# A GRU, attention and expert kernel on eight cores: later loads, and a last weight chunk taken gate by gate

## The chip, the cores and the metric

The kernel runs on all 8 cores of one Trainium2 chip, four to a die. Each core works alone: two cores share a batch element and compute the same recurrence and attention for it, then each its own half of the expert stage. The metric is the device time of the slowest core, in microseconds (us). TensorE's clock is granted by the chip at one of two levels, 2.4 GHz (1.00 in the rows) or 1.2 GHz (0.50).

## The reference

For each of 4 batch elements with 512 tokens of width 512:

- a GRU over the 512 tokens, one step after the other: `gi = x @ W_ih + b_ih`, `gh = h @ W_hh + b_hh`, `r = sigmoid(i_r + h_r)`, `z = sigmoid(i_z + h_z)`, `n = tanh(i_n + r * h_n)`, `h = (1 - z) * n + z * h`. Both weights are 512 x 1536, float32;
- latent attention with 16 heads on the states (causal), added to `x`;
- a mix over 8 token blocks and a layer norm;
- an expert stage: three 2048 x 512 weights rounded to -1, 0 or 1 times the mean of their absolute values, `silu(up) * gate`, then down; added to `x`.

## The kernel before

**The stages.** A preamble loads and splits the GRU's weights and computes its input part for the first 128 tokens. Then comes a loop of 512 steps, written out instruction by instruction (nothing branches), in which all else is hidden that can be: `between(t)` on each engine holds the side work of step t. After the last step come the rest of the attention and the expert stage.

**The preamble.** SyncE issues the loads in the order of its program, on one hardware queue: the first tokens (L330), the state weights `w_hh` in four chunks of 768 KB (`load_whh`, L333) and the input weights `w_ih` in four chunks of 768 KB (`load_wih`, L336), with four small constants between them (L341), then the other tokens (L348, 768 KB), the weights of the attention's latents (L349 and L351), seven tables, a second copy of the tokens (L355, 1 MB) and the first of the mix's weights (L359). GpSimd loads the expert weights for their means into two buffers `raw` of 256 KB, on a queue of its own (L1279), the first two at once. Both queues feed the same 16 DMA engines.

ScalarE and VectorE split each `w_hh` chunk into float16 high and low parts (L759, L980, L763). TensorE multiplies each `w_ih` chunk c with the first 128 tokens (L691), for gates r, z and n in this order, 12 products of 128x128 a chunk, which the trace shows as 24 instructions; the bank of a gate is complete after chunk 3. ScalarE keeps r's bank (L940), VectorE z's and n's (L985), into `gate_in`. Then ScalarE puts n's column 0 (L796) and those of r and z (L800), and TensorE starts on step 0.

**A step.** TensorE multiplies the state with the weights of r and z (L427, L434) and then of n (L442, L445); VectorE turns and adds (L999 to L1002, L993), ScalarE applies tanh (L774 to L778), VectorE scans (L1007) and forms the new state (L1013, L1015, L1018), and ScalarE writes it into the history (L791, signalled on `h_kept`). L1013 runs once a step and serves here as the step's mark. A step needs the one before, so every delay of any step moves all that follows.

**The side work that the change touches.** Steps 2 to 73: the input part of tokens 128 to 511, half of one 128x128 product sum a step (`gate_input`, L392; `keep_gate_input`, L769). `ABS_STEP` is 2: at steps 2, 4, ..., 96 ScalarE adds up one piece of the absolute expert weights (L805), and GpSimd then loads the next but one. From step 76 on the head weights are folded, three steps a head (`FOLD_STEP`, L891 and L899 on ScalarE). `LIMIT_STEP` (100) and the steps of the rounding to -1, 0 and 1 follow from `ABS_STEP`. Latent weights are split from step 15, the mix's weights from step 33; the other tables are first needed after step 128.

## Time and profile before

| | |
|---|---|
| median of 3 runs | 1563.33 us (1561.55 to 1565.58) |
| profiled execution | 1564.23 us, span of its slowest core (core 3) 1562.7 us |
| spans of the 8 cores | 1551.6 to 1562.7 us |
| busy shares, core 3 | TensorE 94%, VectorE 68%, ScalarE 49% |
| moved over the whole span | 67.8 MB, 43 GB/s on average |
| moved in the first of 40 slices (39 us) | 283 GB/s, DMA engines over 80% busy |

Times in rows are counted from a core's first instruction. A busy TensorE counts as busy while its products stand in its pipeline, so 94% doesn't mean that it sets the pace; in a loop of dependent steps what counts is how long a step takes. "idle before <-releaser" in brackets says what an engine waited for; "issue" is a wait for nothing that semaphores show.

### The profile page before, as it was taken

To read this page: it belongs to the slowest core of one execution; us is meant where nothing else is said; L and a number is where in the kernel's file an instruction comes from. 1 tells how busy PE (TensorE), PEld (TensorE's weight loads), DVE (VectorE), ACT (ScalarE), POOL (GpSimd) and SP (SyncE) were. 2 spreads that over 40 slices of the span, in tenths; PEclk is the share of its full clock that TensorE was granted. 3 is DMA by queue.
4 is the path that set the end of the run, shared out by engine and by line. 5 is a ranking of instruction groups with operands and counts; after the bars stand their busy time and mean duration, and the time that the engine had idled before them with its cause. 6 is when DMAs were issued, how large, how long until landed. Compare 5 with 4: busy or idle time off the path is not lost. (4 is left out here: it accounts for less than half of the span.)

```text
span 1562.7 us, 88965 instructions; the slowest of 8 cores (1551.6 to 1562.7 us)
## 1 busy us (share of the span) xinstructions
PE 1474.9 (94%) x38599; PEld 1150.3 (74%) x38599; DVE 1061.0 (68%) x5542; ACT 758.3 (49%) x4211; POOL 85.4 (5%) x159
## 2 busy tenths in 40 slices
PE   5999999999999999999999999999999999999998
PEld 4677777676778877777777777777777776777777
DVE  3466656778777767777777877776667666666543
ACT  4466666655445544444444444444444444444322
POOL 0000010000100000101110110000000000000000
PEclk9699999999999999999999999999999999999989
DMA  8112233422100001111111111000000000000400
GB/s 283 49 57 65 75 95 106 136 76 68 44 14 4 4 7 31 44 45 41 37 39 39 38 51 34 31 4 4 4 4 4 4 4 4 4 4 10 157 1 14
DMA packets 20935, 67.80 MB, mean 43 GB/s; under 512 B 4928, under 2 KB 7744, under 8 KB 20032
## 3 DMA queue, kind: packets, MB, share of 16 engines
q0 software_dynamic: 9984, 31.47, 6.7%
q1 hardware_dynamic: 10560, 30.65, 6.2%
q8 instruction: 302, 4.95, 1.3%
q14 instruction: 89, 0.73, 0.2%
HBM read 55.29 MB, written 6.82 MB: 40 GB/s over the span
## 5 line engine op out<-in xcount | busy, mean ns | idle before, releaser
L442 PEld LDWEIGHTS bank<-h_parts,late 128*128 128x128 f16 x8192 | 433.6, 96 | 117.2 <-issue 108.0
L442 PE MATMUL bank<-h_parts,late 128*128 128x2 f16 x8192 | 478.7, 165 | 0.4
L445 PE MATMUL bank<-h_parts,late 128*128 128x4 f16 x8192 | 472.1, 165 | 1.3 <-issue 1.3
L445 PEld LDWEIGHTS bank<-h_parts,late 128*128 128x128 f16 x8192 | 439.0, 96 | 1.4 <-issue 1.4
L774 ACT ACTIVATE n_coef<-pre 128x4 f32<-128x4 f32 x512 | 107.4, 210 | 556.7 <-DVE pre L993 556.7
L427 PE MATMUL bank<-late,h_parts 128*2 128x256 f16 x8192 | 316.1, 273 | 58.7 <-DVE h_parts L1013 51.9
L999 DVE STREAM_TRANSPOSE turn<-bank 128x128 f32<-128x128 f32 x512 | 161.9, 316 | 231.2 <-PE bank L434 227.0
L434 PE MATMUL bank<-late,h_parts 128*2 128x256 f16 x8192 | 317.8, 274 | 0.0
L427 PEld LDWEIGHTS bank<-late,h_parts 128*2 128x2 f16 x8192 | 150.5, 81 | 195.7 <-DVE h_parts L1013 168.2
L434 PEld LDWEIGHTS bank<-late,h_parts 128*2 128x2 f16 x8192 | 195.6, 84 | 32.5 <-DVE h_parts L1018 0.5
L1013 DVE TENSOR_TENSOR_SCAN h_parts<-h_coef,bank 128x32 f16<-128x32 f32 x512 | 112.7, 220 | 127.8 <-ACT bank L778 127.8
L993 DVE TENSOR_REDUCE pre<-turn 128x4 f32<-128x12 f32 x1024 | 160.2, 156 | 18.9
L776 ACT ACTIVATE h_coef<-pre 128x4 f32<-128x4 f32 x512 | 107.3, 210 | 75.0
L787 ACT ACTIVATE bank<-h_full 128x8 f32<-128x8 f32 x511 | 90.9, 178 | 66.5 <-DVE h_full L1015 61.8
L1002 DVE STREAM_TRANSPOSE turn<-bank 128x64 f32<-128x64 f32 x512 | 122.7, 240 | 0.0
L791 ACT ACTIVATE hist<-h_parts 128x8 f16<-128x8 f16 x512 | 120.3, 235 | 0.7 <-DVE h_parts L1018 0.7
L1007 DVE TENSOR_TENSOR_SCAN n_sum<-n_coef,bank 128x24 f32<-128x24 f32 x512 | 104.3, 204 | 4.8 <-PE bank L445 2.2
L1000 DVE STREAM_TRANSPOSE turn<-bank 128x64 f32<-128x64 f32 x512 | 105.9, 207 | 0.0
L800 ACT ACTIVATE turn<-late 128x8 f32<-128x8 f32 x512 | 103.2, 202 | 0.0
L1018 DVE TENSOR_TENSOR h_parts<-h_full,h_parts 128x4 f16<-128x4 f32 x512 | 91.0, 178 | 17.5
L1015 DVE TENSOR_TENSOR_SCAN h_full<-h_coef,bank 128x32 f32<-128x32 f32 x512 | 99.4, 194 | 0.2
L778 ACT ACTIVATE bank<-n_sum 128x8 f32<-128x8 f32 x512 | 93.2, 182 | 2.9 <-DVE n_sum L1007 2.1
(180 smaller groups left out, 1731.0 us busy)
## 6 DMA issues: line engine op xcount, KB each, us to landing
raw<-in_ffn POOLq DMA_DIRECT2D x96, 256.0 KB, 3.3
fold_in<-in_fold SPq DMA_DIRECT2D x16, 576.0 KB, 3.9
late<-tern_scratch SPq DMA_DIRECT2D x3, 2048.0 KB, 16.7
wqk_mem<-in_w_hh SPq DMA_DIRECT2D x4, 768.0 KB, 12.3
wvo_mem<-in_w_ih SPq DMA_DIRECT2D x4, 768.0 KB, 16.2
tern_scratch<-abs_out POOLq DMA_DIRECT2D x24, 128.0 KB, 2.4
tern_scratch<-tern_piece POOLq DMA_DIRECT2D x24, 128.0 KB, 2.2
w_rope_in<-in_w_rope SPq DMA_DIRECT2D x8, 192.0 KB, 4.5
```

Source lines behind the costliest of these rows:

```text
L427: pe.matmul(rz_bank[32 * j:32 * j + 2, 0:2 * P], h_parts[:, c, 6:8], w_low[:, c, j * 2 * P:j * 2 * P + 2 * P], start=(c == 0), stop=False, ...
L434: mm = pe.matmul(rz_bank[32 * j:32 * j + 2, 0:2 * P], h_parts[:, c, 4:6], w_high[:, c, j * 2 * P:j * 2 * P + 2 * P], start=False, stop=(c ...
L442: pe.matmul(n_terms[:, m, 1:5:2], w_low[:, c, RZ + m * P:RZ + m * P + P], h_parts[:, c, 6:7].to_broadcast([P, 2]), start=(m == 0 and c == ...
L445: mm = pe.matmul(n_terms[:, m, 1:5].rearrange("p (i s) -> p i s", i=2), w_high[:, c, RZ + m * P:RZ + m * P + P], h_parts[:, c, 4:6].unsque ...
L774: act.activation(n_coef[:, :, 3], pre[:, 0], ACT.Tanh, scale=0.5 / UP).then_inc(r_and_s, 1)
L776: act.activation(h_coef[:, :, 2], pre[:, 1], ACT.Tanh, scale=-0.5 / UP).then_inc(z_gate, 1)
L791: act.activation(hist[:, :, :, t].rearrange("p s c -> p c s"), h_parts[:, :, 4:6], ACT.Copy).then_inc(h_kept, 1)
L993: dve.tensor_reduce(pre[:, i], turn_sums[i], AX_X, ALU.add).then_inc(signal, 1)
L999: dve.transpose(turn[:, 0, :, 1:33], rz_bank[:, 0:P]).then_inc(turned, 1)
L1000: dve.transpose(turn[:, 1, 0:C // 2, 1:33], rz_bank[:, P:P + HALF_P]).then_inc(turned, 1)
L1002: dve.transpose(turn[:, 1, C // 2:, 1:33], rz_bank[:, P + HALF_P:2 * P]).then_inc(turned, 1)
L1013: dve.tensor_tensor_scan(flat(h_parts[:]), flat(h_coef[:]), n_bank[:, 8 * C:16 * C], 0.0, ALU.mult, ALU.add).then_inc(h_done, 1)
```

## The change

It packs three of the small constants into one array, `first`, and takes the fourth (`ident`) to the late tables; it issues `first` after chunk 2 of `w_ih`. Chunk 3 of `w_ih` is loaded in three parts, one a gate, each with its own semaphore, and TensorE waits for each before that gate's products. The tokens 128 to 511 are loaded in three parts: the first after the weights, the others after steps 16 and 22. Loads now wait on `h_kept` (the number of steps done): the first two pieces of expert weights for 2 and 5, the latents' weights for 5 and 11, and the tables and the mix's weights for 27, the tables one at a time behind the mix's. `ABS_STEP` becomes 8. VectorE splits all four `w_hh` chunks before it touches the constants, and keeps n's first 16 columns first (`FIRST_COLS`), then the other 112.

```diff
-    in_bias = sb("in_bias", [P, GC])
-    state_bias = sb("state_bias", [P, GC])
-    h0 = sb("h0", [P, C])
+    first_mem = sb("first_mem", [P, 2 * GC + C])
+    in_bias, state_bias, h0 = first_mem[:, 0:GC], first_mem[:, GC:2 * GC], first_mem[:, 2 * GC:]
...
+    FIRST_COLS = 16
...
-    ABS_STEP = 2
+    ABS_STEP = 8
...
             load_whh(0)
             load_wih(0)
-            for dst, src in ((ident, "ident"), (in_bias, "in_bias"), (state_bias, "state_bias"), (h0, "h0")):
-                sp.dma_start(dst[:], a[src]).then_inc(ld_const, 16)
             load_whh(1)
             load_whh(2)
             load_wih(1)
             load_whh(3)
             load_wih(2)
-            load_wih(3)
-            sp.dma_start(x_t[:, :, P:], a["x_t"][:, :, P:]).then_inc(ld_x[1], 16)
+            sp.dma_start(first_mem[:], a["first"]).then_inc(ld_const, 16)
+            for g in range(GATES):
+                cols = slice(g * D, g * D + D)
+                sp.dma_start(w_ih[:, C - 1, cols], a["w_ih"][:, C - 1, cols]).then_inc(ld_wih_last[g], 16)
+            def load_x(tile):
+                cols = slice(tile * P, tile * P + P)
+                sp.dma_start(x_t[:, :, cols], a["x_t"][:, :, cols]).then_inc(ld_x[tile], 16)
+            load_x(1)
+            sp.wait_ge(h_kept, 5)
             sp.dma_start(qa_raw, a["w_qa"]).then_inc(ld_lat_w[0], 16)
+            sp.wait_ge(h_kept, 11)
             sp.wait_ge(w_split[2], C)
             sp.dma_start(kva_raw, a["w_kva"]).then_inc(ld_lat_w[1], 16)
-            for dst, src in ((rope, "rope"), (rope_q, "rope_q"), (dup, "dup"),
-                             (ident_bf, "ident_bf"), (causal, "causal"), (ln_q, "ln_q"), (ln_kv, "ln_kv"),
-                             (x1_t, "x_t")):
-                sp.dma_start(dst[:], a[src]).then_inc(ld_att, 16)
+            sp.wait_ge(h_kept, 16)
+            load_x(2)
+            sp.wait_ge(h_kept, 22)
+            load_x(3)
+            sp.wait_ge(h_kept, 27)
+            late_loads = [(ident, "ident"), (rope, "rope"), (rope_q, "rope_q"), (dup, "dup"), (ident_bf, "ident_bf"),
+                          (causal, "causal"), (ln_q, "ln_q"), (ln_kv, "ln_kv"), (x1_t, "x_t")]
             for i in range(2 * C):
                 if i > 0:
                     sp.wait_ge(mix_out, 2 * i)
                 sp.dma_start(mix_in, a[("wk_t", "wo_t")[i // C]][:, i % C]).then_inc(ld_mix, 16)
+                for dst, src in late_loads[i:i + 1] if i < 2 * C - 1 else late_loads[i:]:
+                    sp.dma_start(dst[:], a[src]).then_inc(ld_att, 16)
...
             for c in range(C):
-                pe.wait_ge(ld_wih[c], 16)
                 for g, out in enumerate((q_bank, y_bank, s_bank)):
+                    if c == C - 1:
+                        pe.wait_ge(ld_wih_last[g], 16)
+                    elif g == 0:
+                        pe.wait_ge(ld_wih[c], 16)
...
-            pe.wait_ge(ld_x[1], 16)
...
-            split_rest(0)
+            for c in range(C):
+                split_rest(c)
             dve.wait_ge(ld_const, 16 * N_CONST)
...
-            for g, out in ((1, y_bank), (2, s_bank)):
-                dve.wait_ge(gi_mm, g + 1)
-                kept = keep_first_inputs(g, out)
-            kept.then_inc(gi_first, 1)
+            dve.wait_ge(gi_mm, 2)
+            keep_first_inputs(1, y_bank, 0, P)
+            dve.wait_ge(gi_mm, 3)
+            keep_first_inputs(2, s_bank, 0, FIRST_COLS).then_inc(gi_first, 1)
+            keep_first_inputs(2, s_bank, FIRST_COLS, P).then_inc(gi_rest, 1)
...
             for i in range(NPIECE):
-                if i >= 2:
+                if i < 2:
+                    pool.wait_ge(h_kept, 3 * i + 2)
+                else:
                     pool.wait_ge(abs_done, i - 1)
                 load_raw(i, i)
```

TensorE's `gate_input` also waits for its tile of tokens and, once, for `gi_rest`, and ScalarE's `put_n` waits for `gi_rest` at step 16.

## Rows read from the trace of the kernel before

**Rows 1.** Spans and mean granted clock of four of the cores.
```profile
core 0: 1558.7 us, clock 0.991
...
core 3: 1562.7 us, clock 0.986
core 4: 1557.3 us, clock 0.993
...
core 6: 1551.6 us, clock 0.997
```

**Rows 2.** Instructions of L1013, core 3 and core 4: count, durations, first and last start.
```profile
L1013 DVE TENSOR_TENSOR_SCAN h_parts<-h_coef,bank x512: 219/220/222, 35.0 to 1443.1; 128x32 f16<-128x32 f32 x171
...
L1013 DVE TENSOR_TENSOR_SCAN h_parts<-h_coef,bank x512: 219/220/222, 38.4 to 1438.0; 128x32 f16<-128x32 f32 x171
```

**Rows 3.** Timeline, core 4, end of preamble: start, us, engine, line, [idle before].
```profile
14.77 5.36 PE L691 MATMUL bank<-x_t,wvo_mem 128*128 128x128 f32 x24 [14.77 <-DMA wvo_mem<-in_w_ih]
23.91 5.49 PE L691 MATMUL bank<-x_t,wvo_mem 128*128 128x128 f32 x24 [3.78 <-DMA wvo_mem<-in_w_ih]
29.89 5.73 PE L691 MATMUL bank<-x_t,wvo_mem 128*128 128x128 f32 x48 [0.49 <-DMA wvo_mem<-in_w_ih]
...
36.38 0.18 ACT L796 ACTIVATE bank<-late 128x4 f32<-128x4 f32 x1 [1.24 <-DVE late L985]
...
34.84 1.51 DVE L985 SCALAR_TENSOR_TENSOR late<-bank,in_bias 128x512 f32<-128x512 f32 x2 [4.46 <-PE bank L691]
37.08 0.32 DVE L999 STREAM_TRANSPOSE turn<-bank 128x128 f32<-128x128 f32 x1 [0.73 <-PE bank L434]
```

**Rows 4.** The loads of `w_ih` chunks 2 and 3, core 4: issue times, time to landing.
```profile
L336 SPq DMA_DIRECT2D wvo_mem<-in_w_ih x2: 993/1015/1037, 9.0 to 10.0; - x2
...
DMA to landing us min/median/max: 20.8/21.3/21.8
```

**Rows 5.** DMA of core 4, 0 to 14 us: queue share of 16 engines; one issue.
```profile
q0 software_dynamic: 160, 0.52, 19.6%
...
ident<-in_ident SPq DMA_DIRECT2D x1, 64.0 KB, 8.7
```

**Rows 6.** Core 4 by windows: us, busy (count) by engine, PEclk, DMA share, GB/s.
```profile
25.00:30.00 5.00, 4.51 (x22) 4.21 (x21) 2.22 (x2) 3.27 (x3) 0.00 (x0) 0.50 0.97 309
```

**Rows 7.** Timeline of core 3 in step 3, TensorE and VectorE.
```profile
42.25 0.16 PE L442 MATMUL bank<-h_parts,late 128*128 128x2 f16 x1
43.72 0.18 PE L445 MATMUL bank<-h_parts,late 128*128 128x4 f16 x1 [1.31 <-issue]
...
44.44 0.20 DVE L1007 TENSOR_TENSOR_SCAN n_sum<-n_coef,bank 128x24 f32<-128x24 f32 x1 [1.47 <-PE bank L445]
```

**Rows 8.** Core 3 by windows, columns as in rows 6.
```profile
36.00:40.00 4.00, 3.79 (x117) 3.06 (x106) 2.40 (x15) 1.39 (x8) 0.00 (x0) 1.00 0.90 283
...
46.00:70.00 24.00, 24.00 (x446) 17.04 (x439) 9.97 (x58) 9.45 (x52) 1.61 (x3) 0.50 0.12 35
70.00:74.00 4.00, 3.57 (x93) 2.84 (x93) 2.44 (x15) 2.77 (x17) 0.54 (x1) 1.00 0.23 56
```

**Rows 9.** DMA of core 3, 36 to 44 us: instruction queues.
```profile
q14 instruction: 2, 0.02, 1.0%
q8 instruction: 1, 0.02, 0.8%
```

**Rows 10.** Timeline, marks of steps 4 and 5 on core 3.
```profile
47.84 0.22 DVE L1013 TENSOR_TENSOR_SCAN h_parts<-h_coef,bank 128x32 f16<-128x32 f32 x1 [0.25 <-ACT bank L778]
...
51.65 0.22 DVE L1013 TENSOR_TENSOR_SCAN h_parts<-h_coef,bank 128x32 f16<-128x32 f32 x1 [0.25 <-ACT bank L778]
```

**Rows 11.** Core 0: TensorE's stall in step 86, window after, marks of 85 and 88.
```profile
269.42 0.18 PE L445 MATMUL bank<-h_parts,late 128*128 128x4 f16 x1 [1.02 <-issue]
...
270.00:277.00 7.00, 7.00 (x116) 4.50 (x113) 2.95 (x14) 2.79 (x15) 0.54 (x1) 0.53 0.41 126
...
266.92 0.22 DVE L1013 TENSOR_TENSOR_SCAN h_parts<-h_coef,bank 128x32 f16<-128x32 f32 x1 [0.25 <-ACT bank L778]
...
278.58 0.22 DVE L1013 TENSOR_TENSOR_SCAN h_parts<-h_coef,bank 128x32 f16<-128x32 f32 x1 [0.25 <-ACT bank L778]
```

**Rows 12.** Timeline, core 6: marks of steps 81 to 85.
```profile
255.60 0.22 DVE L1013 TENSOR_TENSOR_SCAN h_parts<-h_coef,bank 128x32 f16<-128x32 f32 x1 [0.25 <-ACT bank L778]
258.30 0.22 DVE L1013 TENSOR_TENSOR_SCAN h_parts<-h_coef,bank 128x32 f16<-128x32 f32 x1 [0.25 <-ACT bank L778]
261.06 0.22 DVE L1013 TENSOR_TENSOR_SCAN h_parts<-h_coef,bank 128x32 f16<-128x32 f32 x1 [0.25 <-ACT bank L778]
263.76 0.22 DVE L1013 TENSOR_TENSOR_SCAN h_parts<-h_coef,bank 128x32 f16<-128x32 f32 x1 [0.25 <-ACT bank L778]
266.63 0.22 DVE L1013 TENSOR_TENSOR_SCAN h_parts<-h_coef,bank 128x32 f16<-128x32 f32 x1 [0.25 <-ACT bank L778]
```

More of the change, by code:

```diff
@@ L234, in recurrence_and_attention @@
     ld_whh = [sem(f"ld_whh{c}") for c in range(C)]
-    ld_wih = [sem(f"ld_wih{c}") for c in range(C)]
-    ld_x = [sem("ld_x_first"), sem("ld_x_rest")]
+    ld_wih = [sem(f"ld_wih{c}") for c in range(C - 1)]
+    ld_wih_last = [sem(f"ld_wih_last_{gate}") for gate in ("r", "z", "n")]
+    ld_x = [sem(f"ld_x{tile}") for tile in range(NT)]
     ld_const = sem("ld_const")
@@ L245, in recurrence_and_attention @@
     bias_step = sem("bias_step")
-    gi_mm, gi_kept, gi_first = sem("gi_mm"), sem("gi_kept"), sem("gi_first")
+    gi_mm, gi_kept, gi_first, gi_rest = sem("gi_mm"), sem("gi_kept"), sem("gi_first"), sem("gi_rest")
+    FIRST_COLS = 16
     qk_mm, qk_high, qk_out = sem("qk_mm"), sem("qk_high"), sem("qk_out")
@@ L323, in recurrence_and_attention @@
     h_arg = n_bank[:, 8 * C:16 * C].rearrange("p (m s) -> p m s", s=8)
-    N_CONST = 4
-    N_ATT = 8
+    N_CONST = 1
+    N_ATT = 9
     with nc.Block() as block:
@@ L388, in gate_input @@
                 tile, m = divmod(i, GC)
+                if part == 0 and m == 0:
+                    pe.wait_ge(ld_x[tile], 16)
+                if part == 0 and i == GC:
+                    pe.wait_ge(gi_rest, 1)
                 if part == 0 and i >= GC + 2:
@@ L794, in put_n @@
             def put_n(t):
+                if t == FIRST_COLS:
+                    act.wait_ge(gi_rest, 1)
                 act.activation(n_terms[:, :, 5], gate_in[:, 2 * C:, t], ACT.Copy).then_inc(n_put, 1)
@@ L980, in split_rest, with keep_first_inputs @@
                 dve.tensor_tensor(w_raw[:, c], w_raw[:, c], w_high[:, c], ALU.subtract).then_inc(w_split[1], 1)
-            def keep_first_inputs(g, bank):
+            def keep_first_inputs(g, bank, start, end):
                 cells = slice(g * C, g * C + C)
                 return dve.scalar_tensor_tensor(
-                    gate_in[:, cells, 0:P], bank[:].rearrange("p (k n) -> p k n", k=C), UP * (2 if g == 2 else 1),
-                    in_bias[:, cells].unsqueeze(2).to_broadcast([P, C, P]), ALU.mult, ALU.add)
+                    gate_in[:, cells, start:end], bank[:].rearrange("p (k n) -> p k n", k=C)[:, :, start:end],
+                    UP * (2 if g == 2 else 1), in_bias[:, cells].unsqueeze(2).to_broadcast([P, C, end - start]),
+                    ALU.mult, ALU.add)
             def step(t):
@@ L1233, in _ @@
                                      ).then_inc(h_low, 1)
-            split_rest(1)
-            for c in range(2, C):
-                split_rest(c)
             dve.wait_ge(bias_step, 4)
-            for g, out in ((1, y_bank), (2, s_bank)):
-                dve.wait_ge(gi_mm, g + 1)
-                kept = keep_first_inputs(g, out)
-            kept.then_inc(gi_first, 1)
+            dve.wait_ge(gi_mm, 2)
[3 more added lines that the diff above has]
+            keep_first_inputs(2, s_bank, FIRST_COLS, P).then_inc(gi_rest, 1)
             for t in range(T):
@@ L1627 @@
     arrays["w_hh"] = state_tiles(gate_cols(np32(L0_cond_W_hh)))
-    arrays["in_bias"], arrays["state_bias"] = b_ih, b_hh
     w_qb = np32(L0_attn_w_q_b).reshape(QL, NH, DN + DR)
@@ L1659, in own @@
         return {"x_t": x[b].T.reshape(C, P, T).transpose(1, 0, 2),
-                "h0": cond[b].reshape(4, C, 32).transpose(0, 2, 1).reshape(P, C), "half_pick": pick}
+                "first": np.concatenate([b_ih, b_hh, cond[b].reshape(4, C, 32).transpose(0, 2, 1).reshape(P, C)], axis=1),
+                "half_pick": pick}
     arrays = {k: np.ascontiguousarray(v) for k, v in arrays.items()}
```

## The prediction

> **What bounds the kernel now.** The views were read in this order: the cores' spans, the marks of the steps on each core, the end of the preamble on TensorE, the landings behind it, and then the places where a step took longer than its neighbours.
>
> The spans first: core 3 is the slowest with 1562.7 us, core 0 has 1558.7, core 4 1557.3 and core 6 1551.6, and the order of the clocks is that of the spans turned round [rows 1]. Next the marks [rows 2]. Core 4 makes its first at 38.4 and its last at 1438.0, 1399.6 us for 511 steps; core 3 starts 3.4 us earlier, at 35.0, and yet ends at 1443.1, after 1408.1 us. So there are three terms: the start of the recurrence (35.0 and 38.4 us), the 511 steps (1399.6 where nothing disturbs them), and the rest (1557.3 - 1438.0 = 119.3 us), which the change leaves alone. The reader is to see that the cores that start late and run undisturbed and the one that starts early and is disturbed end within 5.4 us of each other.
>
> The start: on core 4 TensorE works on chunk 0 from 14.77, on chunk 1 from 23.91 and on chunks 2 and 3 in one piece from 29.89 to 35.62, the first of these after a wait for the load [rows 3]. Chunk 2 landed at 9.0 + 20.8 = 29.8 us and chunk 3 at 10.0 + 21.8 = 31.8 [rows 4], or 0.9 us before TensorE, at 5.73 / 2 = 2.87 a chunk, came to it at 32.76. The landing of chunk 2 and two chunks of products set the start; chunk 3 is not late. The first mark comes 38.4 - 35.6 = 2.8 us after the products.
>
> The disturbance: in step 3 of core 3 TensorE stands still for 1.31 us in the middle of a run of products, waiting for "issue", and VectorE waits 1.47 us for it [rows 7]. The DMA engines are 0.90 busy with bulk loads just before [rows 8], and in the same 8 us the instruction queues moved three blocks [rows 9]: I read the stall as TensorE's own code arriving late behind data. From 46 to 70 us the granted clock is 0.50 [rows 8], the lower level, and a step takes 51.65 - 47.84 = 3.81 us [rows 10] against 2.70 [rows 12]. Stall and low clock together make 1408.1 - 1399.6 = 8.5 us. Core 0 shows the same in small in step 86, while head weights are loaded: 1.02 us of "issue", then the low clock for most of 7 us, and three steps in 278.58 - 266.92 = 11.66 instead of 8.10, so 3.6 us [rows 11].
>
> **Start of the recurrence.** Ahead of chunk 2 the engines now move 256 KB of tokens, four `w_hh` chunks and three of `w_ih` (5632 KB), the two pieces of expert weights (512 KB) and the constants (78 KB). The last two go. By bytes that is 590 KB (0.60 MB), at the 309 GB/s of core 4's window [rows 6] 1.95 us. By time it is more: GpSimd's queue took 19.6% of the engines over 14 us, 2.74 us [rows 5]; the constants come on top, with 64 KB for `ident` [rows 5] (0.2 us by bytes) and three of tiny packets; and SyncE needs no time for four issues between the chunks, so 3.2 us is the upper end. I take 2.6. Everything behind shifts with it: chunk 2 on core 4 lands at 27.2, TensorE ends at 27.2 + 5.73 = 32.9, and the first mark falls at 35.8. -2.6 us, between -1.9 and -3.2 at unchanged clocks.
>
> **Chunk 3 by gates.** Loads of 256 KB land about 0.7 to 0.8 us apart if the chunk's 2 us [rows 4] are shared out, so r's part lands near 28.0 and n's near 29.4, with the packed constants (0.1 us) ahead of them. TensorE comes to r at 27.2 + 2.87 = 30.1 and to n at about 32.0. All three parts are early, so the split gains nothing: 0. Without that cover (chunk 3 landing after TensorE is through chunk 2) it would be worth up to two thirds of a chunk, 1.9 us. It costs nothing either unless n's part is 2.6 us later than said.
>
> **Constants and VectorE's order.** They land after chunk 2, near 27.3; the biases and the first state take VectorE under 1 us, and r's bank is not complete before 31.0. Hidden by a chunk of products, with 2 us to spare: 0.
>
> **n's first 16 columns.** L985 ended at 34.84 + 1.51 = 36.35, and `put_n` followed at 36.38, while VectorE's first transposition waited for TensorE's product of r and z until 37.08 [rows 3]. Putting n 0.6 us earlier meets a step that waits for L434; the other 112 columns (0.6 us) end before that product does. 0; uncovered it would be 0.5 either way.
>
> **Steps 2 to 27.** Of the loads that made the engines busy at 36 to 40 us [rows 8], only the tokens of tile 1 (256 KB) stay before step 2, and they have landed by then. The code of step 3 has at most 256 KB of `raw` beside it. So the stall of core 3 goes, and 8.5 us of that core. What is late next is core 4 (1557.3) and core 0 (1558.7, with its own stall, which stays). The waits on `h_kept` hold SyncE and GpSimd only; queued behind them are the latents' weights (step 5, used at 15), `kva` (11, used at 23), tokens (16 and 22, used at 26 and 50), and the tables. By the shortest distance, 4 steps or 10.8 us for 512 KB or less, none is late; the `raw` pieces are asked for at steps 8 and 10.
>
> **`ABS_STEP` 8.** The sums at steps 100 and 102 now meet a head's copies on ScalarE. Such meetings cost 261.06 - 258.30 - 2.70 = 0.06 and 266.63 - 263.76 - 2.70 = 0.17 [rows 12]; steps 2 to 6 gain nothing. +0.2 us. The rounding moves by one free slot: 0, within 0.2.
>
> **The sum.** The profiled execution's own time is 1564.23, 1.5 above its span. An undisturbed core 4: 1557.3 - 2.6 + 0.2 + 1.5 = 1556.4. Core 0 with its stall: 1557.8; the same stall on a late core (4): 1556.4 + 3.6 = 1560.0. The other runs shown, 1561.55 to 1565.58, lie where one core has had a disturbance of 3 to 8 us, so some will remain from the fold's loads. I take **1558.0 us**: the mean of the two cores (1557.1) and 0.9 for a fold's stall that now and then hits a late core. That is 5.3 under the median of 1563.33, whose runs lie on both sides of the profiled one. Its own range is 1555.5 to 1560.5.
>
> **The rivals.**
> A. Only the start moves; the stall is not the loads' doing, or comes back at another block of code. Then 1563.3 - 2.6 + 0.2 = 1560.9. For it: core 0 was stalled with less traffic than core 3 (the engines 0.41 busy in the window of rows 11, 0.90 in that of core 3) [rows 8, 11]. Against it: the long one is where the backlog is. The Trainium skill, page "Runtime: NRT & Kernel Launch", section "Instruction fetch mechanics", says that each sequencer fetches its code by a DMA queue of its own, in blocks of 16 KiB, and that crossing a block is mostly hidden; by that rule the 1.31 us would be something else, and the result this rival's. This case's trace has two stalls of over 1 us beside block transfers, which speaks against "hidden" here. Chance 0.27.
> B. The low clock moves onto the last chunks. TensorE had 0.50 from 25 to 30 us on core 4 [rows 6] and took 5.49 us for chunk 1 against 2.87 for a chunk at 1.00 [rows 3]. If the earlier landings put that stretch on chunk 2, the start gains 2.6 and loses 2.6: 1558.0 + 2.6 = 1560.6, and with a stall 1563.5. Chance 0.12.
> C. Slower than before. The loads now at steps 5, 11, 16, 22 and 27 to 61 (768, 512 and 256 KB, and 1 MB at the last) each meet a block of TensorE's code, in a stretch that had only `raw` pieces. One stall of 1.3 us followed by 24 us of low clock costs 8.5; on a late core 1556.4 + 8.5 = 1564.9, above today's median. It decides once one core has such a stall with the low clock behind it, as both stalls of [rows 7, 11] had. Against it: at 309 GB/s [rows 6] a load of 256 KB to 1 MB lasts 0.8 to 3.4 us, and the backlog of the preamble lasted till 40. Two such stalls in one core would give 1573. Chance 0.08.
>
> **How the numbers follow.** 0.53 for the forecast; the three rivals leave 0.47. A change under 0.3%, 4.7 us, is about what a measurement of this kernel can't tell from none: faster means below 1558.6. The forecast's case lies there two times in three or a little more, and A and B each once in four (a larger gain at the start): 0.36 + 0.10 and some for a start that gains 3.2, 0.48. Slower by over 4.7 us needs C twice or on top of B: 0.05. The rest, 0.47, is no difference. The range goes from 1554.5 (both terms at their good ends: 1556.4 less 0.6, less what the later cores' order may give) to 1563.0, which takes in A and most of B.
>
> **What would show it.** First marks near 32.5 to 36 us instead of 35.0 to 38.4; TensorE's chunks 2 and 3 again in one piece, no wait for a gate over 0.1 us; no "issue" stall over 1 us before step 5 on any core, and no stretch of 0.50 before step 76; steps 100 and 102 longer by 0.06 and 0.17. Wrong would be: a wait for n's part, first marks less than 1.5 us earlier, or a low clock between steps 5 and 61.

## The result, and the profile after

The changed kernel takes 1566.31 us in the median of 12 executions, the kernel before, timed in the same rounds, 1561.40. The ratio is 1.0033, with a 95% interval from 1.0017 to 1.0049: slower by about 5 us, where the prediction said 5 us faster (1558.0) and gave a range up to 1563.0. In some executions of every kernel here a whole die shows a lower granted clock and the time is up to 40 us longer; medians and ranges below count them, ratios leave most of them out. The two profiled executions differ by less, 1564.88 against 1564.23, because the one of before holds the long stall of core 3 [rows 1, 2].

The cores' spans and mean granted clocks after the change:

```profile
core 0: 1556.0 us, clock 0.996
...
core 4: 1550.0 us, clock 0.996
core 5: 1559.9 us, clock 0.993
core 6: 1563.1 us, clock 0.988
```

Seven cores are below 1560, and the mean of the eight spans fell from 1556.5 to 1555.7. Core 4 is 7.3 us shorter than before, but 3.4 of that lie behind its last mark, in a part that the change leaves alone. The metric is the slowest core, and now that is core 6, again the one with the lowest clock.

One profile shows one execution. The core times and clocks of the others say more. Of the changed kernel's twelve executions nine took under 1570 us (1560.8 to 1568.0), and eight of these have one to four cores at a mean clock of 0.989 or less; the one with none took 1560.81. Of the 72 executions of the kernel before that took under 1570 us beside the experiments, 27 have such a core. The mean of the eight cores over the nine executions is 1557.8 us, against 1555.6 to 1557.2 for the kernel before on three other chips: as far as chips can be compared, the average core gained nothing either.

The marks of the steps, core 6 and core 4 (count, durations, first and last start):

```profile
L1036 DVE TENSOR_TENSOR_SCAN h_parts<-h_coef,bank x512: 219/221/222, 35.2 to 1443.8; 128x32 f16<-128x32 f32 x171
...
L1036 DVE TENSOR_TENSOR_SCAN h_parts<-h_coef,bank x512: 219/221/221, 33.4 to 1434.1; 128x32 f16<-128x32 f32 x171
```

Against [rows 2] core 4 starts 5.0 us earlier; over all eight cores the mean of the first marks moved from 36.9 to 34.2, so 2.7 us. But its 511 steps take 1400.7 instead of 1399.6, and those of core 6 take 1408.6, the size that core 3 had before. The part behind the last mark is unchanged, 118.6 us on the mean of the cores against 118.2.

The end of the preamble on core 4, which answers [rows 3]: start, duration, engine, line, idle time before.

```profile
19.53 11.08 PE L713 MATMUL bank<-x_t,wvo_mem 128*128 128x128 f32 x72 [3.32 <-DMA wvo_mem<-in_w_ih]
...
30.90 0.18 ACT L818 ACTIVATE bank<-late 128x4 f32<-128x4 f32 x1 [0.77 <-DVE late L1007]
...
29.83 1.57 DVE L1007 SCALAR_TENSOR_TENSOR late<-bank,first_mem 128x512 f32<-128x512 f32 x3 [3.56 <-PE bank L713]
32.07 0.32 DVE L1022 STREAM_TRANSPOSE turn<-bank 128x128 f32<-128x128 f32 x1 [0.67 <-PE bank L453]
```

Chunks 1, 2 and 3 are here one piece of 72 instructions (36 products) without a wait: chunk 2 landed at 24.26, in the middle of that piece. So it is on cores 2, 3, 4 and 7. On the other four TensorE still waits for chunk 2, 0.31 to 2.51 us. No core waits for a part of chunk 3. Chunk 2 landed between 24.3 and 26.0 us on the eight cores (26.6 to 29.8 before), 3.5 us earlier on the mean, so 0.7 us of that did not reach the first mark. Core 6 shows where some of it went:

```profile
25.19 7.25 PE L713 MATMUL bank<-x_t,wvo_mem 128*128 128x128 f32 x48 [2.29 <-DMA wvo_mem<-in_w_ih]
```

Chunks 2 and 3 take 7.22 to 7.25 us on cores 0, 5 and 6, where they took 5.62 to 5.73 before wherever the trace shows them as a piece of their own. On these three cores the granted clock is 0.50 for 3.4 us from 25.2 or 25.3 us on.

**Where the steps got longer.** Most differences come from three places. Step 3 takes 2.70 us on all eight cores, where core 3 had 4.16 and four others 2.86 to 3.29. Step 63 takes 3.03 to 4.63 on all eight, where all had 2.70. Step 297 takes 3.57 to 3.72 on all eight, where all had 2.70. Marks of steps 60 to 63 on core 6, with the next one:

```profile
197.79 0.22 DVE L1036 TENSOR_TENSOR_SCAN h_parts<-h_coef,bank 128x32 f16<-128x32 f32 x1 [0.25 <-ACT bank L798]
200.49 0.22 DVE L1036 TENSOR_TENSOR_SCAN h_parts<-h_coef,bank 128x32 f16<-128x32 f32 x1 [0.25 <-ACT bank L798]
204.25 0.22 DVE L1036 TENSOR_TENSOR_SCAN h_parts<-h_coef,bank 128x32 f16<-128x32 f32 x1 [0.25 <-ACT bank L798]
208.88 0.22 DVE L1036 TENSOR_TENSOR_SCAN h_parts<-h_coef,bank 128x32 f16<-128x32 f32 x1 [0.25 <-ACT bank L798]
212.12 0.22 DVE L1036 TENSOR_TENSOR_SCAN h_parts<-h_coef,bank 128x32 f16<-128x32 f32 x1 [0.25 <-ACT bank L798]
```

A step of 2.70, then 3.76, 4.63 and 3.24. What the engines waited for in them, and what SyncE issued just ahead (timeline, core 6):

```profile
202.80 0.18 PE L461 MATMUL bank<-h_parts,late 128*128 128x2 f16 x1 [0.99 <-ACT bank L818]
208.07 0.17 PE L464 MATMUL bank<-h_parts,late 128*128 128x4 f16 x1 [1.80 <-issue]
...
201.95 0.63 ACT L929 ACTIVATE mix_out<-w_rope_in 128x512 f16<-128x512 f32 x1 [1.10 <-DMA w_rope_in<-in_wo_t]
...
196.85 1.75 SPq L374 DMA_DIRECT2D x_t<-in_x_t  x1
198.64 0.44 SPq L379 DMA_DIRECT2D fold_in<-in_fold  x1
```

The first stall is a chain: the last mix weight is late, ScalarE waits 1.10 us for it, and TensorE 0.99 us for ScalarE. The second is TensorE's own, 1.80 us of "issue" inside a run of products, of the kind that core 3 had in step 3 before [rows 7]. Both lie behind `x_t`, the 1 MB of tokens that step 2 used to cover and that now goes out at step 59. The loads of that stretch and the windows around it, core 6 (for a load: KB and us from issue to landing; windows as in [rows 6]):

```profile
x_t<-in_x_t SPq DMA_DIRECT2D x1, 1024.0 KB, 9.4
fold_in<-in_fold SPq DMA_DIRECT2D x1, 576.0 KB, 10.8
...
w_rope_in<-in_wo_t SPq DMA_DIRECT2D x1, 256.0 KB, 5.9
```

```profile
204.00:209.00 5.00, 2.93 (x71) 2.17 (x70) 2.00 (x11) 2.00 (x12) 0.54 (x1) 1.00 0.78 306
209.00:213.00 4.00, 3.85 (x76) 2.85 (x80) 2.26 (x13) 2.19 (x13) 0.00 (x0) 0.57 0.58 195
213.00:227.00 14.00, 14.00 (x269) 9.94 (x259) 5.58 (x33) 5.00 (x28) 1.07 (x2) 0.51 0.15 42
```

The engines are 0.78 busy with data, TensorE works 2.93 of 5 us, and then the granted clock is at its lower level for 17 us. In the same stretch of before, `fold_in` landed in 5.1 us. The instruction queue q8 moves packets of 16 KB, one every 1.9 steps. They are read here as blocks of TensorE's code: the pace fits, and TensorE's stalls of "issue" end behind such a packet when it comes late. Cut into one-microsecond windows, core 6 of before moved one block at 191, 196, 203 and 207 us; after the change at 191, 197, 205 and 209, the third 8 us behind the second, where it had been 7. In all, steps 36 to 71 of core 6 are 8.3 us longer than before. That is the slowest core.

**Step 297.** GpSimd's queue on core 4, and VectorE's wait two steps on:

```profile
838.30 0.54 POOL L1307 DMA_DIRECT2D tern_scratch<-tern_piece  x1 [12.50 <-DVE tern_piece L1147]
841.43 0.55 POOL L1301 DMA_DIRECT2D raw<-in_ffn  x1 [2.58 <-issue]
...
844.44 0.47 DVE L1159 TENSOR_SCALAR abs_out<-raw,limits 128x256 f16<-128x256 f32 x1 [1.03 <-DMA raw<-in_ffn]
```

The same place of GpSimd's queue before the change:

```profile
831.99 0.54 POOL L1285 DMA_DIRECT2D tern_scratch<-tern_piece  x1 [4.33 <-DVE tern_piece L1124]
835.10 0.55 POOL L1279 DMA_DIRECT2D raw<-in_ffn  x1 [2.57 <-issue]
```

GpSimd stands for 2.57 to 2.58 us between a store and the next load, waiting for nothing that the profile shows, in both kernels and before the same load of its program. So it was there all along and nobody waited. With the slots moved by one, VectorE comes to this piece earlier relative to the load, and waits 1.03 us.

### The profile page after: what moved, and what is told of

It is laid out like the page before. It is cut to its first block and busy times, and to the rows that moved or that the text cites. A ratio compares the mean times of both kernels' runs of the same rounds, so it can differ in the third digit from the quotient of the medians.

```text
span 1563.1 us, 88972 instructions; the slowest of 8 cores (1550.0 to 1563.1 us)
## 1 busy us (share of the span) xinstructions
PE 1472.5 (94%) x38599; PEld 1148.4 (73%) x38599; DVE 1062.1 (68%) x5543; ACT 757.0 (48%) x4211; POOL 85.4 (5%) x159
## 5 line engine op out<-in xcount | busy, mean ns | idle before, releaser
L1016 DVE TENSOR_REDUCE pre<-turn 128x4 f32<-128x12 f32 x1024 | 160.1, 156 | 18.9
## 6 DMA issues: line engine op xcount, KB each, us to landing
late<-tern_scratch SPq DMA_DIRECT2D x3, 2048.0 KB, 15.4
```

The source lines that it names most:

```text
L1016: dve.tensor_reduce(pre[:, i], turn_sums[i], AX_X, ALU.add).then_inc(signal, 1)
```

## The experiments

Each kernel was timed against the kernel before on the same chip; a ratio below 1 is faster than before. Experiments 1 to 4 shared one chip, 5 to 7 and 10 a second, 8 and 9 a third.

**1. The 1 MB of tokens asked for at step 24.** Against the changed kernel:

```diff
+             sp.wait_ge(h_kept, 24)
+             sp.dma_start(x1_t[:], a["x_t"]).then_inc(ld_att, 16)
...
-                           (causal, "causal"), (ln_q, "ln_q"), (ln_kv, "ln_kv"), (x1_t, "x_t")]
+                           (causal, "causal"), (ln_q, "ln_q"), (ln_kv, "ln_kv")]
```

> The changed kernel with one edit: the 1 MB second copy of the tokens (x1_t) is loaded after step 24, alone, instead of behind the mix's last weights after step 59. Theory T (traffic): in the changed kernel steps 62 and 63 are long by 0.3 to 2 us on all 8 cores because 1 MB, 256 KB of mix weights and 576 KB of head weights are asked for at once, the mix's weights and TensorE's code arrive late, and the low clock follows. Then steps 62 and 63 return to 2.70 us on every core, no low clock near 200 us, and the median comes 2 to 5 us under the changed kernel's 1566.3; a stall of under 0.5 us near step 25 is possible. Rival P (position): the stall belongs to the place in TensorE's code, and stays at steps 62 and 63 within 0.3 us. Step 297 stays long by 0.9 us under both.

1564.46 us (1559.64 to 1592.11), ratio 0.9996 (0.9980 to 1.0012). Steps 62 and 63 are back at 2.70 on six of eight cores (core 2: 3.37, core 7: 3.07), and no core has a low clock from 26 to 446 us. Steps 36 to 71 are 0.06 us longer than before on the mean of the cores, against 2.05 in the changed kernel. The median is 1.9 us under the changed kernel's, just short of the 2 that were expected; by the ratios it is 5.8. Step 297 stays at 3.57 to 3.71. It is what makes this profile's slowest core: the windows of core 4 from step 297 on.

```profile
842.00:850.00 8.00, 6.70 (x179) 4.88 (x180) 5.16 (x26) 2.74 (x17) 1.62 (x3) 0.92 0.29 86
850.00:870.00 20.00, 19.36 (x444) 14.28 (x441) 12.92 (x68) 7.82 (x47) 1.08 (x2) 0.69 0.08 23
```

Its wait for `raw` is 1.10 us, its clock is low for 13.7 us from 848.8 on, and steps 281 to 310 cost it 5.5 us more; it ends at 1560.6, the next core at 1557.6. A wait of 1 us on VectorE had here the same sequel as a stall of TensorE.

**2. The first sums at the old slots.** Against the changed kernel:

```diff
-     ABS_STEP = 8
+     ABS_STEP = 4
...
-                     pool.wait_ge(h_kept, 3 * i + 2)
+                     pool.wait_ge(h_kept, i + 1)
```

> The changed kernel with ABS_STEP 4 for 8, and the first two pieces of expert weights asked for after steps 1 and 2 instead of 2 and 5. Theory S (slots): with 8 the rounding to -1, 0, 1 runs one free step later than before the change, so that GpSimd's own stall of 2.57 us between a store and the next load, which the kernel before has too, falls where VectorE needs the piece two steps later; this is the 0.87 us of step 297 on all cores. Then with 4, which gives the same free steps as 2, step 297 goes back to 2.70 on all cores, and the other odd differences of steps 142, 170, 265, 339 and 409 go too: the undisturbed 511 steps are shorter by about 1 us. Rival: the stall of step 297 has to do with the load order of the preamble, and stays. Steps 62 and 63 stay long. Median 1 us under the changed kernel's 1566.3, 1564 to 1567.

1564.95 us (1561.65 to 1589.69), ratio 1.0015 (1.0003 to 1.0027). GpSimd's pause stands where it stood:

```profile
830.48 0.54 POOL L1307 DMA_DIRECT2D tern_scratch<-tern_piece  x1 [4.33 <-DVE tern_piece L1147]
833.60 0.55 POOL L1301 DMA_DIRECT2D raw<-in_ffn  x1 [2.58 <-issue]
```

and step 297 takes 2.70 on all eight cores. Step 63 is long on all eight (3.25 to 6.12), and four cores have 10 to 24 us of low clock behind it. So the two places are separate: each edit mends its own and leaves the other. The old slots are not free: steps 123, 190 and 246 are each 0.24 to 0.26 us longer here and in all kernels with this edit and the changed preamble; on an undisturbed core only about 0.3 us of the 0.87 is left.

**3. Both.**

> Both edits at once: x1_t after step 24, ABS_STEP 4 with the first pieces after steps 1 and 2. If traffic (T) and slots (S) are the whole loss, this leaves the gain of the start: first marks near 33 to 35.5 us, 511 steps in 1399.5 to 1400.5 us on undisturbed cores, and a median of 1556 to 1559.5, under the 1561.4 of the kernel before and 7 to 10 under the changed one. If low clocks come back elsewhere (at the loads of steps 5, 11, 16 and 22 or at the fold), 1560 to 1563.

1558.63 us (1556.09 to 1583.43), ratio 0.9979 (0.9966 to 0.9992). Step 297 is 2.70 on all cores, and steps 62 and 63 on five. Of the burst, the mix weights and the fold's 576 KB are still there, and cores 0, 6 and 7 feel them: 3.77 and 5.05 at step 62 on cores 0 and 7, 3.44 at 63 on core 6. In the profiled execution core 0 has 20.5 us of low clock from 203.9 on and ends at 1563.2, 7.2 us behind the next; the median says that this is not the rule, and of the ten executions under 1570 us this is the only one with a core at 0.989 or less (experiment 2: all eleven, experiment 1: four of eight).

**4. The `raw` loads alone moved, in the kernel before.**

```diff
-     ABS_STEP = 2
+     ABS_STEP = 4
...
-                 if i >= 2:
+                 if i < 2:
+                     pool.wait_ge(h_kept, i + 1)
+                 else:
```

> The kernel before with one part of the change: the first two pieces of expert weights (512 KB) are asked for after steps 1 and 2 instead of at the start, and ABS_STEP is 4 for 2. All loads of SyncE as before. The raw loads alone: first marks 1.9 to 2.7 us earlier than 35.0 to 38.4, so most of the start's gain; if instead the constants between the chunks are what delays the start, the first marks move by under 1 us. The backlog of tables stays, so a stall of TensorE in step 3 with the low clock behind it can still come on an early core. Median 1 to 3 us under the kernel before.

1562.26 us (1557.41 to 1587.42), ratio 0.9996 (0.9981 to 1.0012). First marks at 35.6 on the mean, 1.3 earlier than before, less than the 1.9 to 2.7 expected; the prediction gave 2.74 of its start to these loads by the time that GpSimd's queue took. Chunk 2 of `w_ih` lands 1.8 us earlier. The backlog still stands, and so does the stall of step 3, now worst on core 0. Timeline and windows of that core:

```profile
45.24 0.18 PE L445 MATMUL bank<-h_parts,late 128*128 128x4 f16 x1 [2.96 <-issue]
```

```profile
36.00:40.00 4.00, 3.79 (x113) 3.14 (x104) 2.54 (x15) 1.50 (x9) 1.27 (x2) 1.00 0.95 249
40.00:44.00 4.00, 1.77 (x47) 1.18 (x45) 1.41 (x9) 1.28 (x8) 0.00 (x0) 1.00 0.87 205
```

Step 3 takes 5.81 us there. It isn't two or three `raw` pieces that stall TensorE, but the full queue behind them.

**5. The constants behind chunk 2 as well** (added to experiment 4; VectorE splits all `w_hh` chunks ahead of them, as in the change):

```diff
-             for dst, src in ((ident, "ident"), (in_bias, "in_bias"), (state_bias, "state_bias"), (h0, "h0")):
-                 sp.dma_start(dst[:], a[src]).then_inc(ld_const, 16)
...
+             for dst, src in ((ident, "ident"), (in_bias, "in_bias"), (state_bias, "state_bias"), (h0, "h0")):
+                 sp.dma_start(dst[:], a[src]).then_inc(ld_const, 16)
```

> The kernel b1 (before, with the expert pieces after steps 1 and 2 and ABS_STEP 4) with the four constants issued behind chunk 2 of w_ih and VectorE splitting all w_hh chunks ahead of them; all other loads as before. It splits the start's gain: b1 had a mean first mark of 35.6 against 36.9 before and 34.2 after. If the issue of the four constants held the later chunks up, the mean is 34.2 to 34.8; if the rest comes from what follows the chunks (tables not queued behind them), it stays at 35.2 to 35.8. Median 1 us under b1's 1562.3 in the first case, the same in the second.

1560.70 us (1556.25 to 1587.48), ratio 0.9989 (0.9973 to 1.0004). First marks at 34.2, as in the changed kernel: 78 KB in four small loads were worth 1.4 us, as much as 512 KB of `raw`. VectorE's order changed with them, but the loads themselves came sooner: chunk 1 of `w_hh` landed 1.3 us earlier on the mean than in experiment 4 (13.2 to 15.4 against 14.8 to 16.8), chunk 2 of `w_ih` 1.9. The 1 MB of tokens is still in flight until 40.0 to 42.2 us, and step 3 is long on five cores (2.85 to 3.68), with `raw` out of the way.

**6. The last chunk in one load, n's bank kept in one piece** (the changed kernel without these two edits):

```diff
-             for g in range(GATES):
...
-                 sp.dma_start(w_ih[:, C - 1, cols], a["w_ih"][:, C - 1, cols]).then_inc(ld_wih_last[g], 16)
+             sp.dma_start(w_ih[:, C - 1], a["w_ih"][:, C - 1]).then_inc(ld_wih_last[0], 16)
...
-             keep_first_inputs(2, s_bank, 0, FIRST_COLS).then_inc(gi_first, 1)
-             keep_first_inputs(2, s_bank, FIRST_COLS, P).then_inc(gi_rest, 1)
+             keep_first_inputs(2, s_bank, 0, P).then_inc(gi_first, 1)
```

> The changed kernel with chunk 3 of w_ih loaded and waited for in one piece and n's bank kept in one piece. The sum of the prediction gave both edits 0: first marks as in the changed kernel (32.8 to 35.4, mean 34.2) within 0.4 us in the mean. Rival: the earlier landings have made chunk 3 the last to arrive, and the split is worth up to 1.9 us: then the mean of the first marks is 35 to 36. Median as the changed kernel, 1564 to 1567.

1566.55 us (1560.74 to 1568.04), ratio 1.0031 (1.0012 to 1.0049), beside 1.0033 of the changed kernel. First marks at 33.6 on the mean, 0.5 earlier, a little more than the 0.4 allowed for. The gates of chunk 3 and n's first columns are worth nothing that shows. Step 63 is long again on all eight cores (3.26 to 5.44); core 2 has 10.2 us of low clock from 854.0, behind step 297.

**7. The loads spread to fall between the code blocks.** In the traces TensorE's blocks come at fixed places of the recurrence, some 1.9 steps apart; in steps: 12.0, 14.0, 15.8, 17.8, 19.7, 21.6, 23.5, 25.5. Against experiment 3:

```diff
+             sp.wait_ge(h_kept, 17)
+             load_att((x1_t, "x_t"))
+             sp.wait_ge(h_kept, 21)
...
-             sp.wait_ge(h_kept, 24)
-             sp.dma_start(x1_t[:], a["x_t"]).then_inc(ld_att, 16)
...
+             sp.wait_ge(h_kept, 30)
...
+                 if head < 2:
+                     sp.wait_ge(h_kept, 65 + 5 * head)
```

with the waits of the other loads moved by one or two steps, the small tables put right behind them and, by the last two lines, the fold's loads held until 65 and 70.

> The kernel a3 (x1_t after step 24, ABS_STEP 4) with the late loads spread further: latent weights after steps 5 and 10, tokens after 14 and 21, x1_t after 17, rope_q after 24, the small tables after 27, the mix's weights from 30 with nothing behind them, and the head weights' first two loads after steps 65 and 70 instead of directly behind the mix's last. Theory T: what is left of the stalls at steps 42, 43, 62 and 63 in a3 comes from loads that meet, so none of these steps is longer than 2.70 by more than 0.1 on any core, no low clock falls between steps 3 and 85, and the median is 1 to 2 us under a3's 1558.6: 1556.5 to 1558.5. Rival: such stalls just turn up at other steps (18, 25, 66, 71), median 1558 to 1561.

1556.61 us (1554.90 to 1586.11), ratio 0.9964 (0.9952 to 0.9976), the best of the study: 9.7 us under the changed kernel's median, and no core at 0.989 or less in its ten executions under 1570 us. Steps 36 to 71 are within 0.2 us of before on all cores, so the fold's loads too have gone from that place. But a long step turned up elsewhere, as the rival had it: the 1 MB is one step too early, and meets the block of 17.8. Core 7, the slowest of this profile: SyncE's issue and TensorE's stall, the marks (step 20 lies between them), and the windows.

```profile
78.54 0.33 SPq L359 DMA_DIRECT2D x_t<-in_x_t  x1
...
87.92 0.16 PE L470 MATMUL bank<-h_parts,late 128*128 128x2 f16 x1 [0.79 <-issue]
```

```profile
85.57 0.22 DVE L1045 TENSOR_TENSOR_SCAN h_parts<-h_coef,bank 128x32 f16<-128x32 f32 x1 [0.25 <-ACT bank L807]
89.20 0.22 DVE L1045 TENSOR_TENSOR_SCAN h_parts<-h_coef,bank 128x32 f16<-128x32 f32 x1 [0.25 <-ACT bank L807]
```

```profile
87.00:90.00 3.00, 2.00 (x55) 1.64 (x56) 1.75 (x10) 1.43 (x8) 0.00 (x0) 0.98 0.03 8
90.00:107.00 17.00, 17.00 (x321) 12.01 (x314) 7.86 (x43) 7.02 (x39) 1.61 (x3) 0.50 0.30 91
```

Step 20 takes 3.63, and 0.79 us of missing code are followed by 17 us of low clock: steps 7 to 35 cost 5.9 us more. The window of the stall itself shows almost no traffic (0.03): the load that made the block late is over by the time the lack is felt. Cores 3 and 5 have a long step 20 too (3.05 and 3.73), without a low clock behind it. The block of 17.8 is late on all eight cores, between 18.1 and 18.9, and the step is long on the three where it came latest, at 18.76 and 18.94.

**8. The 1 MB one step later, at 18.** `sp.wait_ge(h_kept, 17)` becomes 18, nothing else.

> The kernel c1 with the 1 MB x1_t asked for after 18 steps instead of 17, nothing else. In the traces TensorE's code comes in blocks of 16 KB, asked for at fixed places of the loop (in steps: 15.8, 17.8, 19.7, 21.6, 23.5, 25.5, ...). In c1 the load's data moved from about 17.0 to 18.3, over the block of 17.8; on three cores that block came at 18.4 to 18.9 and step 20 was long by 0.35 to 1.03 us, on one with the low clock behind it (5.5 us in all). Theory T2 (a stall comes where a load's data lies over a block's request): from 18 the data moves at 18.0 to 19.3, between two blocks, so step 20 is 2.70 on all 8 cores and steps 17 to 30 show no low clock. Median 1556 to 1557.5, like c1 or 0.5 under it. Rival: any load of 1 MB in the loop stalls a core now and then wherever it stands: a step of 19 to 22 is long by 0.3 us or more on at least two cores.

1557.61 us (1556.42 to 1573.36), ratio 0.9978 (0.9946 to 1.0011), on a chip where the kernel before had 1565.62. Its data now run from 17.8 to between 19.3 and 19.5 on six cores, between the blocks of 17.8 and 19.7; on cores 5 and 7 the first of these blocks comes at 18.2 and the data last till 19.8. Core 7 again:

```profile
81.84 0.33 SPq L359 DMA_DIRECT2D x_t<-in_x_t  x1
```

```profile
83.42 0.22 DVE L1045 TENSOR_TENSOR_SCAN h_parts<-h_coef,bank 128x32 f16<-128x32 f32 x1 [0.25 <-ACT bank L807]
86.12 0.22 DVE L1045 TENSOR_TENSOR_SCAN h_parts<-h_coef,bank 128x32 f16<-128x32 f32 x1 [0.25 <-ACT bank L807]
88.82 0.22 DVE L1045 TENSOR_TENSOR_SCAN h_parts<-h_coef,bank 128x32 f16<-128x32 f32 x1 [0.25 <-ACT bank L807]
```

2.70 and 2.70. In one-microsecond windows the block comes at 83 here, at 85 in experiment 7, though that kernel's marks are 0.6 us earlier. All eight cores have 2.70 in step 20, none of steps 7 to 85 is longer than before by more than 0.07, and there is no low clock between 29 and 444 us. The mean of the spans is 1552.6, the lowest of all profiles (before 1556.5, changed 1555.7, experiment 7 1553.5). The times don't show a gain over experiment 7: the interval takes in 1. What is shown is that step 20 is mended.

**9. The 1 MB at 25 instead of 24** (experiment 3 with this one number changed), so onto the block of 25.5.

> The kernel a3 with x1_t asked for after 25 steps instead of 24: the counterpart. From 24 (a3 and a1, 16 cores) the data moved at 24.0 to 25.3, between the blocks asked for at 23.5 and 25.5, and no core had a long step 24 to 29. Theory T2: from 25 it moves at 25.0 to 26.3, over the block of 25.5, so a step of 26 to 28 is long by 0.3 us or more on at least two of eight cores, maybe with the low clock behind. Rival: no step of 24 to 29 over 2.75 on any core, and what the places of c1 and a3 do is chance. Median as a3's 1558.6 to 1 us over it.

1562.53 us (1557.95 to 1581.62), ratio 0.9990 (0.9957 to 1.0022). The median is 3.9 us over experiment 3's, where 1 at most was expected; by the ratios, which allow for the slower chip, it is 1.7. At 24, no core of experiments 1 and 3 (16 cores) has a long step from 24 to 29. At 25 the block of 25.5 is late on all eight cores, at 26.15 to 26.81, and step 28 takes 3.12, 4.11, 3.79 and 4.16 on cores 0, 3, 5 and 7, the four where it came at 26.47 or later. Core 7, timeline:

```profile
110.03 0.49 PE L448 MATMUL bank<-late,h_parts 128*2 128x256 f16 x10 [1.18 <-issue]
...
108.19 0.22 DVE L1038 TENSOR_TENSOR_SCAN h_parts<-h_coef,bank 128x32 f16<-128x32 f32 x1 [0.25 <-ACT bank L800]
112.35 0.22 DVE L1038 TENSOR_TENSOR_SCAN h_parts<-h_coef,bank 128x32 f16<-128x32 f32 x1 [0.25 <-ACT bank L800]
116.14 0.22 DVE L1038 TENSOR_TENSOR_SCAN h_parts<-h_coef,bank 128x32 f16<-128x32 f32 x1 [0.25 <-ACT bank L800]
```

The slowest cores of this profile are 3 and 7 (1560.1 and 1559.4), those with the long step 28; the other six end between 1550.1 and 1555.6. With experiments 1, 3, 7 and 8 this is the same load at four places. At 17 and 25, where its data cover a request, the block is 0.3 step or more late on all 16 cores and a step is long on seven; at 18 and 24 the block is 0.5 step late at most and no step is long on any of 24. On cores 3, 5 and 7 of experiment 9 the next 320 KB follow the 1 MB without a gap, so part of the delay there may be theirs.

**10. The tables and the 1 MB before step 2, as in the kernel before**, the rest as in experiment 3:

```diff
+             for dst, src in ((rope, "rope"), (rope_q, "rope_q"), (dup, "dup"), (ident_bf, "ident_bf"), (causal, "causal"),
+                              (ln_q, "ln_q"), (ln_kv, "ln_kv"), (ident, "ident"), (x1_t, "x_t")):
+                 sp.dma_start(dst[:], a[src]).then_inc(ld_att, 16)
...
-             sp.wait_ge(h_kept, 24)
-             sp.dma_start(x1_t[:], a["x_t"]).then_inc(ld_att, 16)
```

> The kernel a3 with all seven tables, ident and x1_t (2 MB) issued at once behind the first tile of tokens, as before the change, so that they are in flight in steps 0 to 3; the weights of the latents and the later tokens still wait. Theory T: TensorE's stall in step 3, with the low clock behind it on some core, comes back: at least two of eight cores over 2.75 us in steps 1 to 4 (none of 32 had it in the four profiles with late tables). The first marks stay at 33.4 to 35.5 us. Median 1559 to 1562. Rival: the stall of step 3 was the raw loads' doing, which stay late here: then steps 1 to 4 are 2.70 on all cores and the median is a3's or under it, since the steps 24 to 63 have less to load.

1558.70 us (1555.40 to 1596.20), ratio 0.9983 (0.9967 to 0.9999): as good as experiment 3. I had counted on the stall of step 3 coming back, and it didn't: steps 1 to 4 take 2.70 us on four cores and 2.87 or 2.88 on the other four, where the granted clock was 0.81. Core 3, 38 to 42 us, here and in the kernel before (DMA share 0.24 against 0.86):

```profile
38.00:42.00 4.00, 3.79 (x108) 3.29 (x104) 2.60 (x15) 1.66 (x10) 0.43 (x1) 1.00 0.24 72
```

```profile
38.00:42.00 4.00, 3.48 (x101) 2.67 (x102) 1.80 (x11) 2.19 (x12) 0.54 (x1) 1.00 0.86 214
```

What the kernel keeps before step 2 is 2.2 MB, about half of what stood there before. Its last and largest piece, the 1 MB, has landed by 34.0 to 36.3 us on the eight cores, and the block of step 3 comes at 40.2 to 42.8. In the kernels with a stall there the same piece landed at 41.8 to 44.3 (before), 41.5 to 44.2 (experiment 4) and 40.0 to 42.2 (experiment 5). So the stall needs the backlog to last until about when the block is asked for. The `raw` loads, which the rival held responsible, wait in experiments 4 and 5 too, and the stall is there. The tables and the 1 MB did not have to go for it: it was enough to take the rest away.

## Why the prediction was wrong, by its steps

**Right.** The bound (the slowest core's start, its steps and its one stretch of low clock) held: 35.2 + 1408.6 + 119.3 for core 6 now, as 35.0 + 1408.1 + 119.6 for core 3 before. Chunk 3 by gates and n's first columns: 0 each, confirmed by experiment 6 and by chunks 2 and 3 in one piece on every core. That the later constants and VectorE's order hold nothing up was not tested by itself; experiment 5, which has both, starts as early as the changed kernel. The stall of core 3 in step 3 is gone on every core, in the profile of the changed kernel and in those of experiments 1 to 3 and 6 to 9. Steps 101 and 103 are longer by the 0.06 and 0.17 that were named for the sums of steps 100 and 102.

**Right in sum, wrong in its parts: the start.** -2.6 was predicted and -2.7 measured, and that is partly luck. The prediction let everything shift with the landing of chunk 2. The landing moved by 3.5 us, and 0.7 was lost behind it: the mechanism of rival B, the low clock on the last chunks, came about on three of eight cores and cost 1.6 us on each, the slowest core 6 among them. The 2.6 was put together as 2.74 us for the `raw` pieces by queue time, less for the constants. Experiments 4 and 5 give 1.3 for the first and 1.4 for the second. By bytes the 512 KB are 1.7 us at the 309 GB/s of [rows 6] and the 78 KB 0.26; a row for the small loads' time in the queue would have been the one to ask for.

**Wrong: "Steps 2 to 27".** The working asked of every moved load whether it was in time for its user, and found 10.8 us of room. It asked only in passing, as rival C, what else was on the way at its new place. The 1 MB of tokens went directly behind the last of the mix's weights, just ahead of the fold's 576 KB: a burst of about 6 us, across a request of TensorE's code. That lengthened step 63 on all eight cores and step 62 on three; over steps 36 to 71 it came to 2.05 us on the mean, and to 8.3 on core 6 with the low clock behind it. Of the signs that the prediction named, "no stretch of 0.50 before step 76" is the one that failed: core 6 has 17.1 us of it from 209.6 on, in steps 63 to 68. The part of the step on core 3's own stall held; the fault was to give the moved loads no cost at their new places. Rival C had mechanism, place ("1 MB at the last"), price (8.5) and time (1564.9, 0.09% under the 1566.31 measured), and 0.08 of the chance. The argument against it, that such a load lasts 3.4 us at most, compared its length with the preamble's backlog; the right comparison is with the gap between two blocks, 5.1 us, and whether the load falls into it. The other half of the misjudgement is the count: eight cores run the same code at the same places, and it is enough that one of them has the low clock. Eight of nine executions had it on at least one, where the kernel before has 27 of 72.

**Wrong: "The rounding moves by one free slot: 0, within 0.2".** The slot was free on VectorE; its input was not ready. Step 297 is 0.87 to 1.02 us longer on every core in the changed kernel, and three of 24 cores (the changed kernel, experiments 1 and 6) had a low clock behind it, the worst of them +5.5 us. The row that would have shown it stood in the trace of before, GpSimd's 2.57 us of "issue" at 835.10.

**How the 5 us come out.** Experiments 1 and 2 take away one cause each; 1.0033 falls to 0.9996 and to 1.0015, and to 0.9979 with both. In us: 5.8, 2.8 and 8.4, and 5.8 + 2.8 = 8.6. The sum fits, though the single intervals are 2 to 2.5 us wide either way, that of the second overlaps the changed kernel's, and so close a fit is partly chance. Without the two, the change would have come out at -3.3 us, 0.9979 of 1562.8, near the forecast of -5.3. The rest of the gap is not settled: in experiment 3 steps 62 and 63 (0.4 to 2.4 us on three cores) and 86, 92 and 113 (0.2 to 1.0) are still long on some cores; that other loads fall there was not looked into. The difference of 2.8 for the second cause is more than the 0.3 us that an undisturbed core shows; that the low clock behind step 297 makes up the rest is argued from the three cores above, not shown.

The Trainium skill, page "Runtime: NRT & Kernel Launch", section "Instruction fetch mechanics", says that blocks of 16 KiB are fetched ahead and that crossing one is mostly hidden. The traces here agree for most of the blocks, the steps around which take 2.70 us. Experiments 7 and 9 show where it ends, with 0.79 to 1.18 us of "issue" on core 7 when a load of 1 MB covers the request, and experiment 4 has 2.96.

## What to carry to other kernels

When loads are moved out of a full stretch, look at what they meet at the new place, not only at when they are needed: note where the engines' code blocks come in the trace (here every 1.9 steps, at fixed places) and let each large load fall between two of them, as experiment 8 does. What has landed before the block is asked for does no harm: experiment 10 leaves 2.2 MB where they were. When work is moved by a slot, look at the queue that feeds it for a pause which nobody waits for yet. Where the time is that of the slowest of eight cores, a small stall that each of them may have is priced by what follows it on the worst one (here a low clock that made up most of 8 us), not by its own length.

## What the runs showed of the hardware

A stall of 0.8 to 3 us in a busy TensorE was often, though not always, followed by a stretch of 3 to 31 us at the lower of its two clock levels (granted 0.50), in which a step takes 3.81 instead of 2.70 us: core 1 of experiment 6 had 30.7 us of it behind step 63. Core 4 in experiment 1 shows it behind a wait that began on VectorE.

The data that delay a block can be gone when the engine runs dry: on core 7 of experiment 7 the load, with 7.2 us from issue to landing, was in at 85.7, 1.4 us before TensorE stood still, and the window of the stall has 0.03 of DMA traffic.

Four small loads (78 KB) near the head of the queue held up the start as much as 512 KB did: 1.4 us (experiment 5, with VectorE's order changed too) and 1.3 us (experiment 4).

How late a block may be: at 18.1 to 18.5 in place of 17.8 (experiment 7) and at 26.15 to 26.26 in place of 25.5 (experiment 9) no step was longer; from 18.76 and from 26.47 on one was. So a delay of 0.7 to 0.8 step, about 2 us, was covered in this kernel, and one of 1.0 step, 2.6 us, was not.

GpSimd's pause of 2.57 to 2.58 us between two DMA issues, at the same place of its code in every kernel looked at, is a stall for which no view shows a wait. Its cause stays open.
